# Loading broadcast routing weights: one transfer per group of four experts in place of four per round

## What was changed

Each group of four experts gets one load over all 128 partitions with a semaphore of its own, eight loads a batch. Before, the groups were loaded in three rounds (groups 0 and 1, 2 to 5, 6 and 7), each of four loads, one for each block of 32 partitions, with one semaphore for the round. A step of batch 0 now waits for its own group alone. The wait ahead of the last two groups' loads of batch 0 stays.

```diff
-ROUNDS = (0, 2, 6, 8)
...
-        weights_in = [[sem(f"weights_in{b}_{n}") for n in range(len(ROUNDS) - 1)] for b in range(BATCHES)]
+        weights_in = [[sem(f"weights_in{b}_{n}") for n in range(GROUPS)] for b in range(BATCHES)]
...
-            def spread(b, n):
-
-                groups = slice(ROUNDS[n], ROUNDS[n + 1])
-                rows = comb_rows[b].rearrange("(g q) t -> q g t", q=4)
-                for q in range(4):
-                    sp.dma_start(weight_tiles[b][32 * q:32 * (q + 1), groups, :],
-                                 rows[q, groups].partition_broadcast(32)).then_inc(weights_in[b][n], 16)
+            def spread(b, g):
+
+                rows = comb_rows[b, 4 * g:4 * (g + 1)].unsqueeze(1).broadcast_to([4, 32, TOKENS])
+                sp.dma_start(weight_tiles[b][:, g, :], rows).then_inc(weights_in[b][g], 16)
...
-                spread(b, 0)
-                spread(b, 1)
-                if b == 0:
-                    sp.wait_ge(att_psum, banks_done(ATT_BANKS, 1, TILES - 1))
-                spread(b, 2)
+                for g in range(GROUPS):
+                    if b == 0 and g == GROUPS - 2:
+                        sp.wait_ge(att_psum, banks_done(ATT_BANKS, 1, TILES - 1))
+                    spread(b, g)
...
-            def weights_here(b, groups):
-
-                for n in range(len(ROUNDS) - 1):
-                    if ROUNDS[n] < groups:
-                        dve.wait_ge(weights_in[b][n], 4 * 16)
+            def weights_here(b, groups=range(GROUPS)):
+
+                for g in groups:
+                    dve.wait_ge(weights_in[b][g], 16)
...
-                weights_here(0, s + 1)
+                weights_here(0, range(s, s + 1))
...
-                weights_here(b, GROUPS)
+                weights_here(b)
...
-                    weights_here(0, s + 1)
+                    weights_here(0, range(s, s + 1))
...
-            weights_here(1, GROUPS)
+            weights_here(1)
```

## The program it belongs to

```python
def _L0_ffn_ref(hidden_states, gate_w, gate_proj, up_proj, down_proj):
    ...
    probs = jax.nn.softmax(router_logits, axis=-1)
    top_w, top_i = jax.lax.top_k(probs, TOP_K)
    top_w = top_w / jnp.sum(top_w, axis=-1, keepdims=True)
    comb = jnp.zeros((t, NUM_EXPERTS), dtype=x.dtype)
    comb = comb.at[jnp.arange(t)[:, None], top_i].add(top_w)
    g = jnp.einsum('th,ehi->eti', x, gate_proj)
    u = jnp.einsum('th,ehi->eti', x, up_proj)
    glu = jax.nn.silu(g) * u
    o = jnp.einsum('eti,eih->eth', glu, down_proj)
    y = jnp.einsum('eth,te->th', o, comb)
    return y.reshape(b, s, h)
...
x = x + _layernorm(_L0_attn_ref(_layernorm(x, axis=-1), ...), axis=-1)
x = x + _layernorm(_L0_ffn_ref(_layernorm(x, axis=-1), ...), axis=-1)
```

## Where the time went without the edit

| | |
|---|---|
| median of 3 runs | 265.94 us (265.31 to 266.51) |
| profiled execution, its own time | 266.16 us |
| its span in the trace | 264.3 us |
| PE busy | 248.9 us (94%) |
| VectorE busy | 169.9 us (64%) |
| ScalarE busy | 127.0 us (48%) |
| GpSimd busy | 127.2 us (48%) |
| loads from the scratch, batch 0: 8 of 128 KB, 4 of 256 KB | median 4.8 us and 5.6 us from issue to landing |
| loads from the scratch, batch 1: 8 of 128 KB, 4 of 256 KB | median 4.6 us and 5.4 us from issue to landing |

### Profiler output for the unedited kernel

One profiled execution on the slowest core, in us unless ns is written; L12 is line 12 of the kernel. 1 busy time (PEld: TensorE's weight loads), 2 busy tenths in 40 slices (PEclk: granted clock), 3 DMA queues, 4 the chain that ended last, 5 costly groups with the idle time before them and its releaser, 6 DMA issues.

```text
span 264.3 us, 3761 instructions
## 1 busy us (share of the span) xinstructions
PE 248.9 (94%) x1144; PEld 202.1 (76%) x1144; DVE 169.9 (64%) x354; ACT 127.0 (48%) x249; POOL 127.2 (48%) x113
## 2 busy tenths in 40 slices
PE   7799989997999899999999999999999999999980
PEld 2588868886787688788888888888888888888860
DVE  3775887465689866385665667876555566554555
ACT  2453345443454656376446355553554535545421
POOL 1411240231765575435665664756657366566511
PEclk9799999999999999999999999999999999999997
DMA  6999900068000000000001920110000000000002
GB/s 190 352 430 428 412 22 0 2 159 168 1 2 1 0 0 0 2 0 0 0 2 46 217 66 2 41 41 0 0 0 0 0 0 0 0 0 0 0 0 79
DMA packets 7452, 17.63 MB, mean 67 GB/s; under 512 B 1232, under 2 KB 4432, under 8 KB 6672
## 3 DMA queue, kind: packets, MB, share of 16 engines
q1 hardware_dynamic: 7440, 17.48, 20.2%
HBM read 16.29 MB, written 1.18 MB: 66 GB/s over the span
## 4 chain that ended last, share of the span: by engine, by line
PE 73%; DVE 11%; issue 5%; DMA 4%; ACT 2%; POOL 2%; SPq 1%; POOLq 0%; DVEq 0%; ACTq 0%
PE psum L393 43%; PE psum L382 27%; DMA turned<-comb_rows 3%; PE psum L408 2%; DVE glu L1019 2%; DVE x_sb L884 2%; DVE stats L852 2%; DVE glu L1023 1%; DMA x_sb<-in_x 1%; SPq L294 1%; POOL rstd L323 1%; DMA comb_rows<-combT 1%; ACT glu L714 1%; DVE y_sb L931 1%; DVE y_sb L872 1%
## 5 line engine op out<-in xcount | busy, mean ns | idle before, releaser
L327 POOL TENSOR_TENSOR guL<-w_raw,guH 128x512 fp32r<-128x512 f32 x48 | 62.6, 1304 | 88.9 <-ACT guH L688 88.9
L393 PE MATMUL psum<-zH,guH 128*128 128x512 f32 x192 | 75.9, 395 | 1.4 <-POOL guL L327 1.4
L393 PE MATMUL psum<-zH,guL 128*128 128x512 f32 x192 | 74.8, 390 | 0.0
L382 PE MATMUL psum<-split 128*128 128x512 f32 x288 | 73.2, 391 | 1.4 <-ACT split L720 1.4
L720 ACT CAST split<-glu 128x512 fp32r<-128x512 f32 x48 | 29.8, 620 | 82.5 <-DVE glu L1023 77.4
L382 PEld LDWEIGHTS psum<-split 128*128 128x128 f32 x288 | 53.7, 188 | 13.6 <-POOL split L331 2.2
L331 POOL TENSOR_TENSOR split<-w_raw,split 128x256 fp32r<-128x256 f32 x48 | 53.7, 1119 | 19.6 <-ACT split L693 19.6
L393 PE MATMUL psum<-zL,guH 128*128 128x512 f32 x192 | 59.2, 389 | 0.0
L1013 DVE TENSOR_TENSOR split<-glu,split 128x512 fp32r<-128x512 f32 x48 | 33.3, 694 | 28.6 <-ACT split L720 28.4
L393 PEld LDWEIGHTS psum<-zH,guH 128*128 128x128 f32 x192 | 36.0, 188 | 10.1 <-issue 1.9
L393 PEld LDWEIGHTS psum<-zL,guH 128*128 128x128 f32 x192 | 36.0, 188 | 7.7
(11 more groups left out here) (94 smaller groups left out, 182.7 us busy)
## 6 DMA issues: line engine op xcount, KB each, us to landing
w_raw<-in_ffn_w SPq DMA_DIRECT2D x6, 1536.0 KB, 16.6
x_sb<-in_x SPq DMA_DIRECT2D x4, 256.0 KB, 3.8
w_att<-in_w_qkvo SPq DMA_DIRECT2D x4, 256.0 KB, 4.6
turned<-comb_rows SPq DMA_DIRECT2D x8, 128.0 KB, 4.8
turned<-comb_rows SPq DMA_DIRECT2D x4, 256.0 KB, 5.6
kv<-comb_rows SPq DMA_DIRECT2D x8, 128.0 KB, 4.6
kv<-comb_rows SPq DMA_DIRECT2D x4, 256.0 KB, 5.4
out<-att SPq DMA_DIRECT2D x8, 128.0 KB, 1.8
```

The lines of the kernel that those rows point to most:

```text
L327: nc.gpsimd.tensor_tensor(guL[:, j, :], w_raw[:, c, 0:GU], guH[:, j, :], ALU.subtract).then_inc(guL_ready, 1)
L382: return nc.tensor.matmul(dst, lhs, rhs, start=start, stop=stop)
L393: mm = nc.tensor.matmul(dst, a, right[second], start=start and n == 0, stop=stop and n == last)
```

## Expected

The prediction took the routing-weight loads to bound batch 0 where the change acts. From 265.9 us it added 8.7 (batch 0) and 25.3 (batch 1) and took off 2 for TensorE's queued work: 298 us, range 268 to 304.

## Timing with the edit

Run time went up by 3.5%.

The kernel takes 274.88 us after the change (274.66 to 275.72, 4 runs) and took 265.81 us before it (265.31 to 266.51, 4 runs): 9.07 us more, a ratio of 1.0354 with an interval of 1.0314 to 1.0394. The profiled execution after took 274.89 us, with a span of 273.1 us.

A forecast was written before the change was run, and what follows sets the result against it.

The forecast's parts named there:

- The load is shared out along the slowest dimension of its source: four rows, four engines.: New routing-weight loads: the source's slowest dimension counts 4, not 32 copies as before, so four DMA engines carry each load.
- The old loads ran at 219 GB/s on sixteen busy engines; at 219/16 = 13.7 GB/s an engine, four move 55 GB/s.: Rate of the new routing-weight loads: 55 GB/s, so 4.8 us a group and 38.3 us a batch.
- Batch 0 loses 8.7 us, as the load of its last group (7) comes late.: Batch 0: group 7 lands near 93.3 us, while its product starts at 84.55 us before the change; 8.7 us lost.
- Batch 1 loses 25.3 us at its first product, less 2 us of work that TensorE has queued.: Batch 1's first product: all eight groups landed near 182.8 us, wanted at 157.53 us; 25.3 us lost, 2 us taken off.
- If an engine reaches 27 GB/s, the time is near 270 us.: Routing-weight loads at 2.4 us a group: batch 0 gains a little, batch 1 loses about 6 us, time near 270 us.
- If all sixteen engines share the load after all, the wait of batch 0 goes, 264.6 us.: Strongest other side, batch 0: group 2 lands in time, 1.3 us of TensorE's wait goes, time 264.6 us.

## Afterwards

### Why the prediction was right in its direction and wrong in its size

The forecast was 298 us, 32 us more than before; the kernel took 274.88 us, 9.07 us more. The main cause of the 9.07 us: the new load's source is four rows, each repeated 32 times, and the load is carried by four DMA engines in place of sixteen. The loads of a batch then take about 24 us from first issue to last landing, and batch 1 waits for all eight groups before its first product. VectorE waited 11.00 us there, TensorE idled 7.09 us and ran at the 1.2 GHz level for some 5 us behind it, which cost about 2.4 us. Keeping each row four times in the scratch, so that the source has 16 rows, brought the time to 265.08 us with only the store four times as large; leaving the loads slow and letting batch 1 wait group by group in its first four steps brought it to 266.93 us. So it takes both: the four engines and the wait for the last group.

- *The load is shared out along the slowest dimension of its source: four rows, four engines.* This was right. Four rows gave a DMA share of 0.26 of sixteen engines; with each row stored twice, eight rows gave 0.51, and with each stored four times, sixteen gave 1.03, with the same 256 KB loads. The Trainium skill, page "DMA: Bandwidth & Descriptors", section "Why a DMA increments its semaphore by 16 and not by 1", states that a transfer uses the largest count of engines up to 16 that divides both slowest dimensions; the three shares agree.
- *The old loads ran at 219 GB/s on sixteen busy engines; at 219/16 = 13.7 GB/s an engine, four move 55 GB/s.* This is the step that failed. Four engines moved 98 to 99 GB/s, 24.5 each: a group's load took 2.7 us where 4.8 were forecast, and the terms for both batches were built on it. The rate of an engine among sixteen busy ones was taken for its own; what holds sixteen of them to 219 GB/s together does not hold four. The prediction had the better figure beside it, 27 GB/s an engine (430/16) from the stretch in which the expert weights are loaded, and gave it the lesser place.
- *Batch 0 loses 8.7 us, as the load of its last group (7) comes late.* That fell with the rate. The product of step 7 started at 83.63 us without a wait for a load; batch 0 as a whole, from its store of the routing weights to that of batch 1, lost 0.6 us, the size by which TensorE's gap ahead of step 2's down product grew (2.02 us for 1.43).
- *Batch 1 loses 25.3 us at its first product, less 2 us of work that TensorE has queued.* The place was right, the wait for all eight groups; the size was not. VectorE's wait measured 11.00 us. Counted from the store of batch 1, the first product started 10.1 us later than before (25.8 us for 15.7), and TensorE stood idle for 7.09 us of these, so that the queued work covered 3 us, not 2.
- *The clock behind the gap* was no term of the sum. Blocks of matmuls that take 0.60, 1.36 and 2.72 us at 2.4 GHz took 1.12, 2.56 and 3.40 after a gap of 7.09 us: about 2.4 us more.
- *If an engine reaches 27 GB/s, the time is near 270 us.* This side case had the better rate and the right place, batch 1. It came out 5 us short, for the larger part since eight loads took 2.7 us each and not 2.4 (some 2 us) and since it left out the clock (about 2.4 us).
- *If all sixteen engines share the load after all, the wait of batch 0 goes, 264.6 us.* They did not share this load, but keeping each row four times in the scratch shows what they give: 265.08 us, TensorE's gap down from 1.43 to 0.43 us. One load and one semaphore for each group then gain about half a per cent (ratio 0.9956, 0.9924 to 0.9988); the form of the source took that away. How much of it is the semaphores and how much the higher rate (259 GB/s for 219) no run separates.

### What to carry to other kernels

Look at the slowest dimension of both sides of a broadcast load before merging several into one: fewer loads can mean fewer engines, and the DMA share of the stretch shows it at once (0.26 is four of sixteen). When a transfer moves to fewer engines, don't carry over the rate that each had in a crowd; take the lower and the higher rate that the trace shows as two cases and weigh them alike. And a late load costs only where a wait joins it: a wait for the last of eight groups cost about 8 us (274.88 for 266.93), waits for each group in its turn nearly nothing.

### What the runs showed of the hardware that was not expected

Four engines (a source of four rows) gave 99 GB/s, eight (each row stored twice) about 186 and sixteen (each stored four times) 259 for the same loads in batch 0: doubling from four to eight nearly doubles the rate, doubling again adds 39%. In batch 1 the eight engines gave 147 GB/s at the same share, four engines 99 as in batch 0, so eight engines have no one rate here.

The loads also hold up the engine that issues them. Instructions on the scratch tensor, kernel after (the issues: least, median and greatest ns, first and last start):

```profile
L291 SPq DMA_DIRECT2D turned<-comb_rows x8: 511/1181/2551, 52.4 to 61.8; - x8
L291 SPq DMA_DIRECT2D kv<-comb_rows x8: 510/890/2551, 142.5 to 151.8; - x8
```

The first issues take 0.51 us, later ones up to 2.55 us, close to the 2.7 us in which one load moves: SyncE seems to wait until an earlier load has made room. Before the change the longest issue took 0.43 us, and with each row stored four times (sixteen engines) 0.61. SyncE had nothing else to do here, so this cost nothing; a kernel whose next store stands behind such loads would feel it.
